# A vision-transformer tower on one core: GpSimd makes the polynomial's constants, VectorE makes two quantization bounds itself

**Profiler page.** The page is one execution under the profiler, slowest core; times in us unless marked ns, Lnnn a source line. Parts: engine busy times, 40 slices in busy tenths (PEclk is TensorE's granted clock), DMA queues, the critical chain, the costliest instruction groups (busy, mean ns, idle before and its releaser), DMA issues.

```text
span 230.1 us, 4409 instructions
## 1 busy us (share of the span) xinstructions
PE 177.0 (77%) x1552; PEld 138.4 (60%) x1552; DVE 170.0 (74%) x439; ACT 134.9 (59%) x194; POOL 46.7 (20%) x71
## 2 busy tenths in 40 slices
PE   2799999897999631777936030999699999999960
PEld 2699985657999531766933030973456556566640
DVE  3587668997998899999588897835557766676640
ACT  0727853758799999994118312035756776777510
POOL 7503921600000000000000003375011112221111
PEclk9999999999555555598555555599999999999997
DMA  6979990002992000000019920022600000000000
GB/s 230 322 236 326 265 221 10 0 0 72 338 326 89 1 0 0 3 0 3 0 50 283 435 128 1 15 74 64 174 9 17 17 20 16 3 17 23 34 6 3
DMA packets 16790, 22.04 MB, mean 96 GB/s; under 512 B 1951, under 2 KB 15968, under 8 KB 16384
## 3 DMA queue, kind: packets, MB, share of 16 engines
q1 hardware_dynamic: 13616, 19.31, 27.2%
q0 software_dynamic: 992, 1.69, 2.2%
q10 hardware_dynamic: 2160, 0.75, 1.4%
HBM read 18.86 MB, written 3.24 MB: 96 GB/s over the span
## 4 chain that ended last, share of the span: by engine, by line
PE 51%; DVE 23%; ACT 13%; DMA 5%; issue 4%; POOL 2%; ACTq 1%; DVEq 0%; POOLq 0%
PE ps L805 10%; PE ps L543 7%; PE ps L783 7%; PE ps L650 5%; DMA area_d<-in_L_tok_W_dram 5%; PE ps L793 5%; ACT area_d L1464 4%; PE ps L778 4%; DVE small L936 3%; DVE small L935 3%; PE ps L636 3%; PE ps L685 3%; DVE small L930 2%; DVE small L931 2%; PE ps L532 2%
## 5 line engine op out<-in xcount | busy, mean ns | idle before, releaser
L1277 DVE TENSOR_TENSOR area_a<-ps,area_d 64x384 f32<-64x384 f32 x48 | 26.7, 556 | 10.3 <-PE ps L785 9.2
L805 PE MATMUL ps<-w_sb,area_a 128*64 x144 | 25.5, 327 | 2.0 <-issue 1.1
L807 PE MATMUL ps<-area_c,area_a 128*64 128x192 f32 x144 | 25.5, 327 | 0.0
L805 PEld LDWEIGHTS ps<-w_sb,area_a 128*64 128x64 f32 x144 | 19.6, 137 | 8.2 <-issue 6.1
L496 POOL DMA_INDIRECT out_dram<-area_a x12 | 11.7, 972 | 56.1 <-DVE area_a L1292 56.1
L668 PE MATMUL ps<-identb,area_a 96*102 96x96 bf16 x128 | 11.1, 257 | 12.9 <-ACT area_d L1464 10.7
L1555 ACT ACTIVATE area_a<-ps 128x768 f32<-128x768 f32 x12 | 9.7, 810 | 17.8 <-PE ps L793 17.8
L807 PEld LDWEIGHTS ps<-area_c,area_a 128*64 128x64 f32 x144 | 19.6, 137 | 0.0
L668 PEld LDWEIGHTS ps<-identb,area_a 96*102 96x102 bf16 x128 | 9.7, 170 | 14.4 <-ACT area_d L1464 11.5
L593 PE MATMUL ps<-w_sb,w_t 96*96 96x512 bf16 (+1 forms) x108 | 17.7, 313 | 0.6 <-POOL w_sb L465 0.6
L783 PE MATMUL ps<-w_sb,area_a 128*64 x48 | 18.1, 499 | 0.0
(11 more groups left out here) (246 smaller groups left out, 443.9 us busy)
## 6 DMA issues: line engine op xcount, KB each, us to landing
w_sb<-in_L_ffn_W_dram SPq DMA_DIRECT2D x6, 768.0 KB, 9.4
area_a<-in_x_dram SPq DMA_DIRECT2D x2, 1536.0 KB, 10.2
w_sb<-in_L_ffn_W_dram SPq DMA_DIRECT2D x2, 1536.0 KB, 12.9
area_d<-in_L_ffn_b_dram SPq DMA_DIRECT2D x1, 3072.0 KB, 14.7
w_rest<-in_L_ffn_W_dram SPq DMA_DIRECT2D x2, 768.0 KB, 15.3
slots<-area_c SPq DMA_DIRECT2D x1, 1176.0 KB, 7.5
area_a<-slots SPq DMA_DIRECT2D x1, 784.0 KB, 4.6
area_c<-in_L_ffn_b_dram SPq DMA_DIRECT2D x1, 768.0 KB, 8.2
```

Source lines behind the costliest of these rows:

```text
L805: pe.matmul(ps[unit(0), Y_BANK, 0:C], h_t[k][:, f, unit(0)], w2_sb[:, even, f, :], start=f == 0, stop=f == FC - 1)
L807: mm = pe.matmul(ps[unit(1), Y_BANK, 0:C], h_t[k][:, f, unit(1)], w2_odd[k][:, f, :], start=f == 0, stop=f == FC - 1)
L1277: v.tensor_tensor(g_sb[k][unit(u), a * FH:(a + 1) * FH], ps[unit(u), 2 * k + a, 0:FH], b1_rows[unit(u), e[u], a * FH:(a + 1) * FH], ALU.ad ...
```

**Old kernel.**

| | before |
|---|---|
| time, median of 3 runs | 233.53 us (232.55 to 234.03) |
| time of the profiled execution | 231.83 us |
| its span in the profile | 230.1 us |
| busy PE / DVE / ACT / POOL | 177.0 / 170.0 / 134.9 / 46.7 us |
| share of the chain that ended last | PE 51%, DVE 23%, ACT 13%, DMA 5%, issue 4%, POOL 2% |
| the all-reduce of barriers 1, 2, 3, 4 starts at | 54.47, 77.61, 118.47, 129.98 us |

**Task.**

```python
def fq_act(x):
    mn = jnp.minimum(x.min(), 0.0)          # over the whole tensor
    mx = jnp.maximum(x.max(), 0.0)
    scale = jnp.maximum((mx - mn) / 255.0, EPS)
    zp = -128 - jnp.round(mn / scale)
    xq = jnp.clip(jnp.round(x / scale) + zp, -128, 127)
    return ((xq - zp) * scale, scale)

def int_log_softmax(x, scale):
    x_int = x / scale
    x_int = x_int - x_int.max(axis=-1, keepdims=True)
    x0, n = (-0.6931, 30)
    x0_int = jnp.floor(x0 / scale)
    x_int = jnp.maximum(x_int, n * x0_int)
    q = jnp.floor(x_int / x0_int)
    r = x_int - x0_int * q
    c0 = 0.35815147
    b_int = jnp.floor(0.96963238 / c0 / scale)
    c_int = jnp.floor(1.0 / c0 / (scale * scale))
    z = r * (r + b_int) + c_int
    exp_int = jnp.clip(jnp.floor(z * jnp.exp2(n - q)), 0.0, None)
    ...

y, _ = fq_act(layernorm(h) @ fq_weight(w_qkv).T + b_qkv)
attn, s_attn = fq_act(q @ k.T * attn_scale)
attn = int_log_softmax(attn, s_attn)
o, _ = fq_act(attn @ v)
o, _ = fq_act(o @ fq_weight(w_proj).T + b_proj)
```

**Change tried.**

- ScalarE's `bound` at the first and third barrier is gone (it now only waits for the scale). VectorE makes the same value with one more operation of its own, `upper_here`. The second and fourth barrier keep ScalarE's bound; at the second it now stands behind the scaling of the row maxima.
- At the second barrier VectorE makes only the reciprocal of the scale (`x0_pos`). GpSimd makes `pol`, `x0_30` and the negated `x0_pos` in 15 operations. VectorE makes `x0_inv` and `q_bias` after the first half's subtraction, ahead of the first half's maximum with `x0_30`.

```diff
@@ gpsimd
-            for i in range(3):
+            for i in range(2):
                 pool.wait_ge(stat_ready, i + 1)
                 pool.partition_all_reduce(gout, gin, 128, RMAX).then_inc(all_max, 1)
+
+            rows, rows_now = tally(pool_pol)
+
+            def then(instruction):
+
+                pool.wait_ge(pool_pol, rows(instruction))
+
+            c0 = np.float32(0.35815147)
+            pool.wait_ge(pol_in, 1)
+            rows(pool.tensor_scalar(pol[:, 0:1], x0_pos, float(np.float32(-0.6931)), None, ALU.mult))
+            rows(pool.tensor_scalar(pol[:, 1:2], x0_pos, float(np.float32(0.96963238) / c0), None, ALU.mult))
+            then(pool.tensor_scalar(pol[:, 2:3], x0_pos, x0_pos, float(np.float32(1.0) / c0), ALU.mult, ALU.mult))
+            rows(pool.tensor_scalar(pol_g, pol, 8388608.0, None, ALU.is_ge))
+            then(pool.tensor_scalar(pol_t, pol, 16777216.0, None, ALU.min))
+            then(pool.tensor_copy(smalli[:, 24:27], pol_t))
+            then(pool.tensor_copy(pol_f, smalli[:, 24:27]))
+            then(pool.tensor_tensor(pol_t, pol_f, pol_t, ALU.subtract))
+            then(pool.tensor_scalar(pol_t, pol_t, 0.0, None, ALU.is_gt))
+            then(pool.tensor_tensor(pol_f, pol_f, pol_t, ALU.subtract))
+            then(pool.tensor_tensor(pol_t, pol, pol_f, ALU.subtract))
+            then(pool.tensor_tensor(pol_t, pol_t, pol_g, ALU.mult))
+            then(pool.tensor_tensor(pol, pol_f, pol_t, ALU.add))
+            then(pool.tensor_scalar(x0_30, pol[:, 0:1], 30.0, None, ALU.mult))
+            pool.tensor_scalar(x0_pos, pol[:, 0:1], -1.0, None, ALU.mult).then_inc(pol_ready, 1)
+
+            pool.wait_ge(stat_ready, 3)
+            pool.partition_all_reduce(gout, gin, 128, RMAX).then_inc(all_max, 1)
@@ vector
+            def upper_here(q):
+                then(v.tensor_scalar(q[2], q[3], q[1], MAGIC, ALU.mult, ALU.add))
+                then(v.tensor_scalar(q[2], q[2], 255.0, None, ALU.add))
+
             def upper(q, which):
                 v.wait_ge(bound_done, which)
                 then(v.tensor_scalar(q[2], q[2], 255.0, None, ALU.add))

             over_all(18, 1)
             scales(q_y)
-            upper(q_y, 1)
+            v.wait_ge(bound_in, 1)
+            upper_here(q_y)
@@
             scales(q_a, a_mul)
-            then(v.reciprocal(x0_pos, q_a[0]))
...
-            then(v.reciprocal(x0_inv, pol[:, 0:1]))
-            then(v.tensor_scalar(q_bias, x0_inv, -0.5, -0.5, ALU.mult, ALU.add))
-            upper(q_a, 2)
+            v.reciprocal(x0_pos, q_a[0]).then_inc(pol_in, 1)
+            upper(q_a, 1)
@@
                 then(v.scalar_tensor_tensor(out=half(xi, i), in0=half(V_, i), scalar=q_a[2][0:R], in1=bc(row_max, i),
                                             op0=ALU.min, op1=ALU.subtract))
+                if i == 0:
+                    v.wait_ge(pol_ready, 1)
+                    then(v.reciprocal(x0_inv, pol[:, 0:1]))
+                    mark(v.tensor_scalar(q_bias, x0_inv, -0.5, -0.5, ALU.mult, ALU.add))
+                v.wait_ge(vec, marked())
                 v.tensor_scalar(half(xi, i), half(xi, i), x0_30[0:R], None, ALU.max).then_inc(xi_ready, 1)
@@
             over_all(8, 3)
             scales(q_o, q_y[0])
-            upper(q_o, 3)
+            v.wait_ge(bound_in, 3)
+            upper_here(q_o)
@@
-            upper(q_p, 4)
+            upper(q_p, 2)
@@ scalar
-            bound(q_y, 1)
+            act.wait_ge(bound_in, 1)
@@
-            bound(q_a, 2)
+            act.wait_ge(bound_in, 2)
             act.activation(row_max[0:R], row_max[0:R], ACT.Identity, bias=magic_c[0:R],
                            scale=q_a[1][0:R]).then_inc(attn_scaled, 1)
+            bound(q_a, 2)
@@
-            bound(q_o, 3)
+            act.wait_ge(bound_in, 3)
```

More of the change, by code:

```diff
@@ L240, in vit_tower @@
         consts = sem("consts")
-        vec, act_s, pool_s = sem("vec"), sem("act_s"), sem("pool_s")
+        vec, act_s, pool_s, pool_pol = sem("vec"), sem("act_s"), sem("pool_s"), sem("pool_pol")
         w_inv_ready, w_rounded, w_int_ready, w_t_psum, w_t_ready = (sem(n) for n in (
@@ L252, in vit_tower @@
         stat_ready, all_max = sem("stat_ready"), sem("all_max")
-        bound_in, bound_done, y_rounded, o_rounded, proj_rounded = (sem(n) for n in (
-            "bound_in", "bound_done", "y_rounded", "o_rounded", "proj_rounded"))
+        bound_in, bound_done, pol_in, pol_ready, y_rounded, o_rounded, proj_rounded = (sem(n) for n in (
+            "bound_in", "bound_done", "pol_in", "pol_ready", "y_rounded", "o_rounded", "proj_rounded"))
         qmask_zero, k_ready, k_exp_ready, k_exp_ready_a = (sem(n) for n in ("qmask_zero", "k_ready", "k_exp_ready", "k_exp_ready_a"))
@@ L1052, in _ @@
             scales(q_a, a_mul)
-            c0 = np.float32(0.35815147)
-            then(v.reciprocal(x0_pos, q_a[0]))
[L1056 to L1070, removed]
-            then(v.reciprocal(x0_inv, pol[:, 0:1]))
-            then(v.tensor_scalar(q_bias, x0_inv, -0.5, -0.5, ALU.mult, ALU.add))
-            upper(q_a, 2)
+            v.reciprocal(x0_pos, q_a[0]).then_inc(pol_in, 1)
+            upper(q_a, 1)
             v.wait_ge(attn_scaled, 1)
```

**Estimate beforehand.** At all three barriers the kernel was said to wait for a chain of one-column operations, not an engine's throughput. Gains of 0.2, 0.3 and 0.3 us sum to 0.8 us, from 233.5 to 232.7 us, range 231.5 to 234.3.

**After the run.** Slower: a run takes 3.0% more time than it did.

The changed kernel is slower: the ratio of its time to that of the kernel before is 1.0304 (95% interval 1.0253 to 1.0354). The medians of six runs each are 237.25 us (236.52 to 239.09) and 233.17 us (232.55 to 234.03), 4.1 us or 1.7% apart. The two profiled executions have spans of 236.4 and 230.1 us, 6.3 us or 2.7% apart. The direction is beyond doubt, the size is somewhere between 4 and 7 us.

A forecast was written before the change was run, and what follows sets the result against it.

The forecast's parts named there:

- the constants at the second barrier: Second barrier: constants made on GpSimd instead of VectorE, xi out near 83.9 instead of 84.1 us, 0.2 us gained.
- the two moved bounds: First and third barrier: ScalarE no longer makes the bound, VectorE's replacements run beside it; 0.3 us gained at each.
- The step that failed: Second barrier: GpSimd runs its 15 operations from about 79.25 us, with the constants ready at about 83.0.
- The price of the operations: Second barrier, GpSimd: some 12 dependent steps of 0.29 us and three overlapped ones of 0.1 make 3.8 us.
- VectorE's tail: Second barrier, behind GpSimd's constants: reciprocal and bias at 0.2 us each, maximum 0.5 us; xi out near 83.9.
- The first barrier: ScalarE's rounding no longer stands 0.29 us behind its bound's start: 0.3 us gained, on the path.
- The third barrier: ScalarE no longer makes the bound ahead of its rounding: 0.3 us gained, on the path.
- The strongest way to the other side: Second barrier: GpSimd's operations cost 0.587 us each, 8.8 us for 15; xi 4.9 us late, time 237.8 us.

The follow-up runs named there:

- the four kernels in between: Follow-ups: kernel before with bounds moved (1.0025) or one GpSimd operation added (1.0088); changed kernel without second all-reduce (1.0021) or with ScalarE's bounds restored (1.0259).
- the constants alone: The changed kernel with ScalarE's bound put back at the first and third barrier: 238.67 us in four runs, ratio 1.0259 to the kernel before.

**Why the prediction was wrong.**

The prediction was 232.7 us, a small gain of 0.8 us, in a range of 231.5 to 234.3; the kernel took 237.25. Of the gain, 0.2 us was to come from the constants at the second barrier and 0.3 us from each of the two moved bounds. Times below are read in the profiles; "xi" stands for the clipped integer scores, and its use is ScalarE's first operation on their first half.

**The step that failed** is the start of GpSimd's chain: it was said to run "from about 79.25", as soon as VectorE's reciprocal was there, with nothing put down for the time between an all-reduce and the arithmetic behind it. It ran from 85.40. The main cause of the measured outcome is the switch of GpSimd's code behind the second all-reduce (a MODIFY_POOL_CONFIG record of 83 ns at 78.4 us), which kept the first operation waiting until 6.05 us behind the reciprocal's start. With that all-reduce replaced by an ordinary operation, and so the switch moved far ahead, it was 0.24 us and the kernel took 232.34 us, as much as the kernel before (ratio 1.0021, 0.9978 to 1.0064). One ordinary operation and one wait added to the kernel before, and nothing else, gave the same late start (85.56 us).

**What the step cost.** From the second all-reduce to ScalarE's use of the first half of xi: 77.61 to 84.13 = 6.52 us before, 77.91 to 90.45 = 12.54 after. Of these 6.02 us the switch is 6.05 - 0.24 = 5.81. The other 0.2 is the new way itself: from the reciprocal's start it would be 0.24 + 4.15 + 0.90 = 5.29 us to the use of xi without the switch, where VectorE's own chain took 84.13 - 79.04 = 5.09. The prediction had a gain of 0.2 us there. In the kernel with the switch out of the way xi was used 7.64 us behind the start of the second barrier, which is 4.90 us less than 12.54 and not 5.8, because one of GpSimd's operations then ran beside a long one of VectorE and took 1.0 us longer. From the use of xi to the third all-reduce it is 34.34 us before and 34.85 after, so nothing of the 6 us is caught up. Before, VectorE alone was busy for 30.57 us of the 34.34. The six traces spread here from 33.15 to 35.74 us. In three of them, those of the kernel before and the changed kernel among them, TensorE's mean granted clock was 0.65 of full speed (its two levels, 1.2 and 2.4 GHz, are 0.5 and 1), and they took 33.15 to 34.85 us; in the other three it was 0.60, and they took 35.50 to 35.74. That is a spread between executions and not the change.

**The price of the operations was nearly right.** They were put at 0.19 us with 0.1 idle between dependent ones, 3.8 us in all, from a small selection at the start of the kernel. They took 4.15 us. VectorE's tail behind them was right: reciprocal at 89.55 to the use of xi at 90.45 is 0.9 us, as forecast.

**The first barrier** was to give 0.3 us because ScalarE no longer makes the bound ahead of its rounding, and this was called on the path. Locally the gain is there: from the all-reduce to the first rounding it was 1.40 us before (54.47 to 55.87) and 1.10 after (55.75 to 56.85):

```profile
56.85 0.78 ACT L1461 ACTIVATE area_a<-area_a,small 96x476 f32<-96x476 f32 x1 [0.27 <-DVE small L1009]
```

But this barrier is not on the path, and the trace before shows it. Its chain that ended last goes into TensorE ahead of the first all-reduce (54.47) and stays there up to the second barrier's reductions, first in transposes and router matmuls, which take nothing that the barrier makes (L622, L630, L636), then in the scores (L650):

```profile
53.57 0.78 ACT area_a L1370
54.40 0.61 PE ps L630 x4
...
60.60 2.36 PE ps L636 x12
62.96 12.09 PE ps L650 x120
75.07 0.58 DVE row_max L1047
```

The chains of the changed kernel and of the four kernels in between run the same way. From the first all-reduce to the second it took 22.16, 22.78 and 21.84 us with the bound moved and 23.14, 21.88 and 23.08 without. That goes with TensorE's mean granted clock in the stretch (0.57, 0.55, 0.58 and 0.54, 0.58, 0.55 of full speed) and not with the bound.

**The third barrier** gave what was forecast: 1.69 us before from all-reduce to first rounding, 126.72 - 125.30 = 1.42 after, and from the third all-reduce to the fourth 11.26, 11.24 and 11.27 us in the three kernels with the bound moved against 11.51, 11.54 and 11.55 in the three without.

Alone the two moved bounds left the time where it was, 231.6 us, ratio 1.0025 (0.9973 to 1.0078), so that a gain of 0.3 us is below what these runs tell apart.

**The strongest way to the other side** had the right sign for the wrong reason. It let each of GpSimd's operations cost 0.587 us and came to 237.8 us, and that this is near the measured 237.25 is luck. The 15 operations took 4.15 us and not 8.8, and the time went ahead of them.

The Trainium skill, on the page "GPSIMD Engine Reference", section "2.1 Instruction dispatch", says that the first call to a freshly loaded kernel pays about 6 us for loading its code, "with no visible profile instruction"; it measures from a MODIFY_POOL_CONFIG to the first UNKNOWN instruction and takes off the wait for the event. This trace agrees, for a return to ordinary arithmetic: 7.0 us from the record at 78.4 to the first operation, and 85.40 - 79.50 = 5.9 us once its input was there.

What could have been seen ahead: the trace before has the MODIFY_POOL_CONFIG between an all-reduce and the next arithmetic (130.3 us), where 8.9 us of waiting for an input hide what it costs. The kernel before never shows GpSimd arithmetic soon after an all-reduce, only a memset, which has no such record and starts 118.69 - 118.47 = 0.22 us behind the third one; the small selection that priced the chain ran at the start of the kernel, with no all-reduce ahead of it.

**What to carry to other kernels.**

Before work is moved onto GpSimd, look at what runs on it just before: here arithmetic behind an all-reduce was put off by about 6 us, for one operation as for fifteen, and only a wait that was longer anyway (8.9 us in the kernel before) hid it. Price an operation from rows in the same neighbourhood, not only of the same size, and look in the trace for records that no line of the source asked for. Before a gain is called on the path, look for the operation in the list of the chain that ended last: the first barrier's bound was not in it.

**What the runs showed of the hardware.**

- The switch from the all-reduce to ordinary arithmetic: its record is 83 ns, and the first operation started 7.0, 7.2 and 7.4 us behind it (78.4 to 85.40 in the changed kernel, 78.4 to 85.56 with the one operation added, 78.1 to 85.50 with the constants alone). A memset behind an all-reduce had no such record ahead of it and started 0.22 us behind the all-reduce's start. With the record at 56.3 us and the input there only at 77.7, the operation started at once (77.78), so a long wait takes in the whole cost.
- Ahead of an all-reduce that follows arithmetic the record is 5 to 11 ns long, and a long wait followed it in every run (in the changed kernel it is at 89.6 us and the all-reduce's input comes at 125.2), so that its price stays open.
- A GpSimd operation with two inputs in SBUF took 1.18 us instead of 0.19 while VectorE ran a two-input operation on 1020 columns, and ended when that did. It was seen once, in the kernel without the second all-reduce, whose constants ran beside that operation (started at 81.79); GpSimd's row ended at 81.79 + 1.18 = 82.97 and VectorE's at 81.64 + 1.28 = 82.92:

```profile
81.64 1.28 DVE L1104 SCALAR_TENSOR_TENSOR area_a<-area_c,small,row_max 119x1020 bf16<-119x1020 f32 x1 [1.10 <-ACT area_c L1500]
```

  The Trainium skill's "GPSIMD Engine Reference", section "1. Specifications", says that GpSimd's interfaces to SBUF are shared with VectorE, with contention where a VectorE instruction has two SBUF inputs. This trace fits that, by one row; no run isolated it.
